# Reordering ScalarE's work in a fused attention and quantized feed-forward block, and moving weight sums between its stages

### Which function is being tuned?

```python
def _quant_weight(w):
    scale = jnp.mean(jnp.abs(w)) + EPS
    wq = jnp.clip(jnp.round(w / scale), -1.0, 1.0)
    return (wq, scale)

def _quant_act(x):
    s = jnp.max(jnp.abs(x), axis=-1, keepdims=True) / 127.0 + EPS
    xq = jnp.clip(jnp.round(x / s), -128.0, 127.0)
    return (xq, s)

def _qlinear(x, w):
    wq, ws = _quant_weight(w)
    xq, xs = _quant_act(x)
    y = jnp.einsum('bsi,oi->bso', xq, wq)
    return y * xs * ws
...
    gate = jax.nn.silu(_qlinear(x, w_gate))
    up = _qlinear(x, w_up)
    return _qlinear(gate * up, w_down)
...
    xn = _layernorm(x, axis=-1)
    x = x + _L0_attn_ref(xn, L0_attn_wq, L0_attn_wk, L0_attn_wv, L0_attn_wo) + _L0_ffn_ref(xn, L0_ffn_w_gate, L0_ffn_w_up, L0_ffn_w_down)
```

### What does the change do?

Three things are altered. In the attention, ScalarE sums 176 pieces instead of 128: the gate weight's and 48 of the down weight, two or three in a unit, each at another step (first, middle, last); the up pieces of VectorE are spread over the steps in the same way, and SyncE's loads of the two kinds alternate by piece. In the first 16 stages five down pieces are summed in each, all by ScalarE, and VectorE's two and the GpSimd loads for them are gone. In each stage ScalarE now makes the first copy after one weight piece instead of two, the second after three instead of four, the third after four; the sums and the down pieces, which stood before and after the third copy, all stand behind it. The load of the first down weight block is also issued ahead of the factors' store and loads. The matmuls are the same.

```diff
@@ -41,8 +41,10 @@
 
 
 ST0 = [sum(n_max(v) for v in range(u)) for u in range(NU + 1)]
-PRE_N = [0] + [2] * 13 + [3] * 2
-PRE0 = [sum(PRE_N[v // NP] for v in range(u)) for u in range(NU + 1)]
+UP_N = [0] + [2] * 13 + [3] * 2
+GD_N = [0, 2] + [3] * 14
+UP0 = [sum(UP_N[v // NP] for v in range(u)) for u in range(NU + 1)]
+GD0 = [sum(GD_N[v // NP] for v in range(u)) for u in range(NU + 1)]
 
 
 def side_step(u):
@@ -50,11 +52,17 @@
     return min(n_max(u) - 1, max(1, n_max(u) // 2))
 
 
-def pre_at(u, s):
-
-    side = (0, 2, 0, 1)[u % NP]
-    n = PRE_N[u // NP]
-    return (n - min(side, n) if s == 0 else 0) + (min(side, n) if s == side_step(u) else 0)
+def up_pieces(u, s):
+
+    at = (side_step(u), n_max(u) - 1, 0) if u % NP == 1 else (0, side_step(u), n_max(u) - 1)
+    at = sorted(at[:UP_N[u // NP]])
+    return [UP0[u] + k for k in range(UP_N[u // NP]) if at[k] == s]
+
+
+def gate_pieces(u, s):
+
+    at = (0, side_step(u), n_max(u) - 1)
+    return [GD0[u] + k for k in range(GD_N[u // NP]) if at[k] == s]
 
 
 BLK = [(u, s) for u in range(NU) for s in range(n_max(u))]
@@ -208,8 +216,8 @@
             for k in range(4):
                 at["w", st + 1, k] = len(at)
         if st < NA:
-            for k in range(6):
-                at["a", 6 * st + k] = len(at)
+            for k in range(5):
+                at["a", 5 * st + k] = len(at)
         for j in down_jobs(st):
             for k in range(2):
                 at["d", j, k] = len(at)
...
@@ -886,7 +892,7 @@
                     shift_parts(w)
             if s == 0 and p == 1 and i + 2 < NT:
                 x_stats(i + 2)
-            for k in range(PRE0[u] + sum(pre_at(u, b) for b in range(s)), PRE0[u] + sum(pre_at(u, b) for b in range(s + 1))):
+            for k in up_pieces(u, s):
                 absum(k)
             if s == side_step(u) and i + 1 < NT:
                 if p == 0:
@@ -979,10 +985,6 @@
         v.memset(rm, 0.0)
         v.wait_ge(d_sxb, 16)
 
-        def absum_down(k):
-            v.wait_ge(d_ab, 16 * (k + 1))
-            v.reduce_sum(wsums[:, 352 + k:353 + k], wpre, axis=AXX, apply_absolute_value=True).then_inc(v_ab)
-
         def hidden(n, k, b, src, order):
 
             v.wait_ge(s_sg, 4 * n + order)
@@ -1047,10 +1049,8 @@
             corner(st, 0, 0, B, 2, 1)
             for j in down_jobs(st - 1)[1:]:
                 down_share(j)
-            if st < NA:
-                absum_down(2 * st)
             if st == NA:
-                v.wait_ge(s_pc, PIECE["a", 95] + 1)
+                v.wait_ge(s_pc, PIECE["a", 79] + 1)
                 v.drain()
                 v.reduce_sum(wred[:, 2:3], wsums[:, 256:384], axis=AXX).then_inc(v_dred)
             if st + 1 < NS:
@@ -1060,8 +1060,6 @@
             corner(st, 2, 1, A, 5, 2)
             for j in down_jobs(st)[:1]:
                 down_share(j)
-            if st < NA:
-                absum_down(2 * st + 1)
             corner(st, 1, 1, C, 6, 3)
             if st == NA:
                 v.wait_ge(t_dsum, 1)
@@ -1208,7 +1206,8 @@
 
         def absum(k):
             s.wait_ge(d_pg, 16 * (k + 1))
-            s.activation(wpg, wpg, AF.Abs, accum_out=wsums[:, k:k + 1]).then_inc(s_abs)
+            col = k if k < 128 else 128 + k
+            s.activation(wpg, wpg, AF.Abs, accum_out=wsums[:, col:col + 1]).then_inc(s_abs)
 
         s.add_instruction(mybir.InstLoadActFuncSet(
             name=s.bass.get_next_instruction_name(), act_func_set_id=6, ins=[], outs=[]))
@@ -1227,7 +1226,7 @@
             weights(u, b)
             for w in last_weighted(st):
                 inverse_sum(w)
-            for k in range(PRE0[u] + sum(pre_at(u, c) for c in range(b)), PRE0[u] + sum(pre_at(u, c) for c in range(b + 1))):
+            for k in gate_pieces(u, b):
                 absum(k)
             if b == 0 and u + 3 < NU:
                 rot_evict(("q", u + 3), 0.125)
@@ -1270,7 +1269,7 @@
         def absum_down(k):
             r = PIECE["a", k]
             s.wait_ge(d_st[r % 3], 16 * (r // 3 + 1))
-            s.activation(stg[r % 3], stg[r % 3], AF.Abs, accum_out=wsums[:, 256 + k:257 + k]).then_inc(s_pc)
+            s.activation(stg[r % 3], stg[r % 3], AF.Abs, accum_out=wsums[:, 304 + k:305 + k]).then_inc(s_pc)
 
         def d_piece(j, k):
             r = PIECE["d", j, k]
@@ -1301,33 +1300,24 @@
             A, n = pair[st % 2], st // 2
             if st + 1 < NS:
                 w_piece(st + 1, 0)
-                w_piece(st + 1, 1)
             keep(st, 0, A, 1)
             if st + 1 < NS:
+                w_piece(st + 1, 1)
                 w_piece(st + 1, 2)
+            keep(st, 1, A, 3)
+            if st + 1 < NS:
                 w_piece(st + 1, 3)
-            keep(st, 1, A, 3)
+            keep(st, 2, pair[3], 4)
             if st % 2:
                 silu(n, 2, 2)
                 silu(n, 1, 3)
             if st < NA:
-                for k in range(3):
-                    absum_down(6 * st + k)
-            for j in down_jobs(st)[:1]:
-                d_piece(j, 0)
-            keep(st, 2, pair[3], 4)
-            if st % 2:
-                silu(n, 3, 4)
-            if st < NA:
-                for k in range(3, 6):
-                    absum_down(6 * st + k)
-            for j in down_jobs(st)[:1]:
-                d_piece(j, 1)
-            for j in down_jobs(st)[1:]:
+                for k in range(5):
+                    absum_down(5 * st + k)
+            for j in down_jobs(st):
                 d_piece(j, 0)
                 d_piece(j, 1)
-            if st % 2 == 0:
-                silu(n, 0, 1)
+            silu(n, 3, 4) if st % 2 else silu(n, 0, 1)
 
         def y_load(n):
 
@@ -1417,13 +1407,17 @@
             i, p = u // NP, u % NP
             if p == 0 and i + 2 < NT:
                 x_load(i + 2)
-            for k in range(PRE0[u], PRE0[u + 1]):
-                if k:
-                    y.wait_ge(s_abs, k)
-                y.dma_start(wpg, pre_src(wg_d, k)).then_inc(d_pg, 16)
-                if k:
-                    y.wait_ge(v_abs, k)
-                y.dma_start(wpu, pre_src(wu_d, k)).then_inc(d_pu, 16)
+            for c in range(3):
+                k = GD0[u] + c
+                if k < GD0[u + 1]:
+                    if k:
+                        y.wait_ge(s_abs, k)
+                    y.dma_start(wpg, pre_src(wg_d, k) if k < 128 else pre_down(k - 128)).then_inc(d_pg, 16)
+                k = UP0[u] + c
+                if k < UP0[u + 1]:
+                    if k:
+                        y.wait_ge(v_abs, k)
+                    y.dma_start(wpu, pre_src(wu_d, k)).then_inc(d_pu, 16)
             if u >= 2:
                 a_store(u - 2)
             if p == 2 and i + 1 < NT:
...
@@ -1492,8 +1486,8 @@
                 for k in range(4):
                     stage_load(("w", st + 1, k), w_src(st + 1, k))
             if st < NA:
-                for k in range(6 * st, 6 * st + 6):
-                    stage_load(("a", k), pre_down(k))
+                for k in range(5 * st, 5 * st + 5):
+                    stage_load(("a", k), pre_down(48 + k))
             if st == NA:
                 y.wait_ge(v_dred, 1)
                 y.dma_start(partd_d.ap().rearrange("o (p t) -> (o p) t", t=1), wred[:, 2:3]).then_inc(d_dred, 16)
...
@@ -1521,11 +1508,20 @@
             off = ((r % 2) * 7 + DFORM[HSWEEPS[k]]) * 16384 + half * 8192
             y.dma_start(wdb[n % 3], wdq_d.ap()[:, off:off + 8192]).then_inc(d_wb[n % 3], 16)
 
+        y.wait_ge(d_wdq, 32 * NS)
+        y.wait_ge(t_p, 7 * NS)
+        weight_load(0)
+        y.wait_ge(v_fT, 1)
+        y.dma_start(f_d.ap().rearrange("o (p t) -> (o p) t", t=128), rowt[:]).then_inc(d_fT, 16)
+
+        def factor_load(g):
+            y.dma_start(fb[:, (g % 2) * 512:(g % 2) * 512 + 512],
+                        f_d.ap()[:, 512 * g:512 * g + 512].broadcast_to([128, 512])).then_inc(d_fb[g % 2], 16)
+
         y.wait_ge(d_fT, 16)
         factor_load(0)
         factor_load(1)
-        y.wait_ge(d_wdq, 32 * NS)
-        for n in range(112):
+        for n in range(1, 112):
             if n in (28, 56):
                 y.wait_ge(v_hs, vector_rounded(n // 28 * 32 - 1))
                 factor_load(n // 28 + 1)
@@ -1606,13 +1602,6 @@
             g.wait_ge(v_rd, 3 * st + order)
             g.tensor_tensor(gt[k], gt[k], sxb[:, b * 1024:(b + 1) * 1024], ALU.mult).then_inc(p_gm)
 
-        def pre_load(k):
-            if k:
-                g.wait_ge(v_ab, k)
-            g.dma_start(wpre, pre_down(96 + k)).then_inc(d_ab, 16)
-
-        g.wait_ge(s_g0, 4)
-        pre_load(0)
         g.wait_ge(d_sxb, 16)
         for st in range(NS):
             n = st // 2
@@ -1624,8 +1613,6 @@
                 h_store(n, 0, 1)
             for j in down_jobs(st - 1)[1:]:
                 forms_store(j)
-            if st < NA:
-                pre_load(2 * st + 1)
             if st % 2 == 0:
                 gate_scale(st, 2, 1, 2)
                 gate_scale(st, 1, 1, 3)
@@ -1634,8 +1621,6 @@
```

(6 more changed lines are left out.)

### Where does the old version spend its time?

The page is one execution under the profiler, slowest core; times in us unless marked ns, Lnnn a source line. Parts: engine busy times, 40 slices in busy tenths (PEclk is TensorE's granted clock), DMA queues, the critical chain, the costliest instruction groups (busy, mean ns, idle before and its releaser), DMA issues.

```text
span 4895.4 us, 62202 instructions; the slowest of 8 cores (4843.8 to 4895.4 us)
## 1 busy us (share of the span) xinstructions
PE 4023.0 (82%) x20779; PEld 1637.9 (33%) x20886; DVE 2847.6 (58%) x3031; ACT 2242.3 (46%) x2428; POOL 1130.2 (23%) x958
## 2 busy tenths in 40 slices
PE   2577777777877876998888999999899959898879
PEld 1222222222222221443333444444344414343334
DVE  1455665666666663135555788787788762525241
ACT  1244444454555554016776787877787720000000
POOL 2222221211111110001112223222223222534330
PEclk7778898899998988999999999999999979899989
DMA  9244333322222255758887666666666576988775
GB/s 142 61 136 123 113 93 105 100 90 78 73 74 77 78 115 134 244 198 237 250 252 213 195 202 209 206 209 185 193 206 201 177 252 210 263 228 239 214 222 181
DMA packets 368041, 829.37 MB, mean 169 GB/s; under 512 B 58450, under 2 KB 218484, under 8 KB 347124
## 3 DMA queue, kind: packets, MB, share of 16 engines
q1 hardware_dynamic: 277972, 590.47, 41.0%
q0 software_dynamic: 71328, 201.35, 14.4%
q10 hardware_dynamic: 18432, 33.56, 2.5%
HBM read 699.43 MB, written 146.82 MB: 173 GB/s over the span
## 4 chain that ended last, share of the span: by engine, by line
PE 37%; DMA 25%; DVE 11%; ACT 9%; issue 7%; ACTq 5%; DVEq 3%; POOL 1%; POOLq 0%; SPq 0%
PE pair L648 10%; PE pair L739 9%; DMA arena<-wuT 7%; DMA arena<-wgT 5%; ACTq L1251 4%; DMA y<-arena 4%; DMA arena<-wdT 4%; PE pair L475 4%; PE pair L628 3%; DVE mx L817 3%; ACT arena L1250 3%; PE pair L542 2%; DMA arena<-h_s 2%; ACT arena L1252 2%; PE pair L528 2%
## 5 line engine op out<-in xcount | busy, mean ns | idle before, releaser
L648 PE MATMUL pair<-arena 128*128 128x512 f16 x7168 | 1591.5, 384 | 135.2 <-ACT arena L1294 133.7
L648 PEld LDWEIGHTS pair<-arena 128*128 128x128 f16 x7168 | 704.0, 99 | 1022.3 <-issue 215.3
L739 PE MATMUL pair<-arena 128*128 128x512 fp8e4 x3584 | 814.3, 391 | 141.3 <-ACT arena L1355 76.0
L1199 ACT ACTIVATE arena<-pair 128x1024 bf16<-128x1024 f32 x544 | 550.6, 1020 | 513.9 <-PE pair L532 513.4
L1250 ACT ACTIVATE arena<-arena,magv,wsinv 128x1024 f32<-128x1024 f32 x384 | 473.0, 1232 | 538.6 <-DMA arena<-wuT 185.8
L817 DVE TENSOR_REDUCE mx<-pair 128x2 f32<-128x1024 f32 x384 | 466.7, 1223 | 161.7 <-PE pair L500 156.7
L739 PEld LDWEIGHTS pair<-arena 128*128 128x128 f16 x3584 | 356.3, 100 | 599.2 <-issue 203.2
L1252 ACT ACTIVATE arena<-arena,nmagv 128x1024 f16<-128x1024 f32 x384 | 441.0, 1148 | 27.5 <-issue 1.4
L528 PE MATMUL pair<-arena 64*128 64x512 bf16 x1088 | 232.4, 420 | 230.5 <-ACT arena L1188 132.3
L1009 DVE TENSOR_TENSOR arena<-pair,arena 128x1024 f32<-128x1024 f32 x192 | 234.4, 1221 | 309.9 <-PE pair L648 187.0
L1355 ACT ACTIVATE arena<-pair 128x1024 f32<-128x1024 f32 x32 | 32.7, 1023 | 806.6 <-DMA y<-arena 476.6
(11 more groups left out here) (133 smaller groups left out, 4466.7 us busy)
## 6 DMA issues: line engine op xcount, KB each, us to landing
arena<-wgT SPq DMA_DIRECT2D x256, 512.0 KB, 4.2
arena<-wuT SPq DMA_DIRECT2D x256, 512.0 KB, 5.2
arena<-wdT SPq DMA_DIRECT2D x224, 512.0 KB, 5.8
arena<-wdq_s SPq DMA_DIRECT2D x112, 1024.0 KB, 7.4
h_s<-arena POOLq DMA_DIRECT2D x128, 512.0 KB, 6.6
arena<-h_s POOLq DMA_DIRECT2D x128, 512.0 KB, 8.8
arena<-x SPq DMA_DIRECT2D x32, 1024.0 KB, 7.1
y<-arena SPq DMA_DIRECT2D x16, 1024.0 KB, 10.4
```

What stands on the lines that cost most here:

```text
L648: ins = t.matmul(dst[:, e * 512:(e + 1) * 512], w[:, c * 128:(c + 1) * 128], x[:, c * 1024 + e * 512:c * 1024 + (e + 1) * 512], start=firs ...
L739: ins = t.matmul(dst[:, e * 512:(e + 1) * 512], h[:, cc * 256 + e * 128:cc * 256 + (e + 1) * 128], wdb[m % 3][:, c * 512:(c + 1) * 512], s ...
L1199: s.activation(pT[g % 4], both(("exp", u, k)), AF.Exp).then_inc(read(("exp", u, k)))
```

### How long did it take before?

| what | value |
|---|---|
| time of the kernel before, 2 runs | 4911.0 us median (4891.14 to 4930.87) |
| the profiled execution | 4896.93 us, span of its slowest core 4895.4 us |
| spans of the 8 cores | 4843.8 to 4895.4 us, mean granted clock 0.918 to 0.923 |
| PE busy | 4023.0 us, 82% of the span |
| DVE busy | 2847.6 us, 58% |
| ACT busy | 2242.3 us, 46% |
| POOL busy | 1130.2 us, 23% |
| gate/up matmuls (L648) | 7168, busy 1591.5 us, PE idle ahead of them 135.2 us |

### What happened to the run time?

Change in run time: -4.7%.

The changed kernel takes 4658.2 us (median of 11 runs, 4652.0 to 4864.8) against 4887.0 us for the kernel before (10 runs): a ratio of 0.953, 95% interval 0.950 to 0.956.

A forecast was written before the change was run, and what follows sets the result against it. The prediction took TensorE to set the pace in the gate/up stages, losing time mostly to ScalarE's copies. Its terms, 55 + 35 + 30 = 120 us off 4911, gave 4790 us, with 8 chances in 10 for 4715 to 4865 us.

The forecast's parts named there:

- The attention, forecast 30 us shorter: Attention: spreading the paired sums over the steps gains 60 us and gives back 30 us, 30 us net.
- The step that failed: Attention: TensorE waits 125.2 us in 34 waits for the query copy behind a pair of sums; 60 us counted as gained.
- more sums and short units: Attention: 48 more ScalarE sums, 59 us, mostly hidden in its waiting; in short units three loads of about 5 us do not fit.
- the 30 us given back: Attention: the loss counted against the 60 us gained, for 48 more sums on ScalarE and for short units.
- The first 16 stages, forecast 55 us shorter: Gate/up stages that also sum: 66 us idle because sums wait for down-weight loads ahead of a copy; 55 us expected back.
- Its premise that no load of a sum would stand ahead of a copy: Stages that also sum: copies start within about a microsecond of their sweep's end, with no sum's load ahead.
- The later stages, forecast 35 us shorter: The 48 stages after those with sums: 64 us of TensorE idle time, of which the new order returns 35 us.
- the danger: Later stages: down pieces come late, so VectorE's share waits and may hold back its corner, needed by the last sweep.
- The earlier load of the first down block: First down weight block's load, issued earlier: claimed to be worth nothing.
- The strongest way to the other side: Attention: a load waited for ahead of every query copy, 60 us longer; late down pieces stall the last sweep; kernel 4920 us.
- the base: Whole kernel: the starting time of 4911 us from which the expected 120 us were taken off.

### Why was the prediction wrong in its size and in one sign?

The forecast was 120 us less, 4790 us; measured were 229 us less, 4658 us. The way was right, the size was not.

The main cause of the gain is in the attention: before the change, ScalarE and VectorE each summed pieces of the gate and up weights in pairs at one step through a single buffer, and both stood for the load of the second piece with work for TensorE behind them. With the sums spread over the steps and nothing else changed, the attention fell from 1941 to 1761 us (of the 229 us of the whole change, 172 us lie in the attention). With the sums left in pairs and the later loads dropped it fell to 1699 us, so the wait for the load was the cost, not the sums.

**The attention, forecast 30 us shorter, became 172 us shorter.** This term missed, and with it the range. The step that failed took TensorE's wait for the query copy, 125.2 us, as all there was to win, counted half of it, and took 30 us off again for more sums and short units. Three things stood against it. First, the stall had two holders. VectorE's pairs stood at the same time as ScalarE's, hidden behind them: with the gate sums alone spread the attention fell by 21 us and TensorE's waits moved to the row maxima (151 us, from 78 us), with the up sums alone by 27 us. A table of waits names only the releaser that came last, so what the second holder would cost by itself is not in it. Secondly, the clock: in the stall that was looked at, 7.7 us of idle TensorE were followed by pairs of matmuls of 0.61 us instead of 0.39 us at a granted clock of 0.50 (1.2 GHz), and in the whole attention of core 0 TensorE was busy 45 us less for the same matmuls as the mean clock rose from 0.86 to 0.91. The forecast had no term for it. Thirdly, the 48 added sums, priced inside the 30 us given back, cost about 8 us (1769 us, against 1761 us with both kinds spread and none added): ScalarE had more than enough waiting to take them in.

**The first 16 stages, forecast 55 us shorter, became 79 us shorter.** The place was right, the reason only in part. The forecast gave it all to the copies' new order. With the old order put back and five sums a stage kept, these stages still fell from 519 to 458 us; the order brought the last 18 us (to 440). The 61 us came from sums that left the stages, and most of it from their loads: with all eight sums kept and the loads of three cut, the stages fell from 520 to 474 us. A stage had twelve loads of 512 KB, with the DMA engines busy 80% of the time (237 GB/s), and now has nine; the prediction never counted these bytes. Of the 79 us, 57 us are less idle time of TensorE, of which the new order gave 14 us, so that the nearness to the forecast's 55 us is luck; the other 23 us are less busy time for the same matmuls, as the mean granted clock rose from 0.93 to 0.98 (means of the 8 cores); the forecast had no term for that. Its premise that no load of a sum would stand ahead of a copy held only within a stage: the first copy of a stage stands behind the five sums of the stage before it, and TensorE still waits 25 us for copies there (80 us before).

**The later stages, forecast 35 us shorter, became 27 us longer.** The sign was wrong. The prediction did name the danger, down pieces that come late for VectorE and hold back its corner, but priced it below the gain. Against the changed kernel with the old order put back, the new order saved 14 us of waits for the copies there (56.8 to 42.5 us, means of the 8 cores) and made 30 us of new ones for the corner (1.9 to 32.0 us), while VectorE waited 153 instead of 27 us for ScalarE (one core of each). That is 16 us more idle time, and TensorE was also busy 9 us longer for the same matmuls: 25 us in all. So the new order of copies and weight pieces brings nothing over all 64 stages: 1681.8 us with it, 1675.1 us without.

**The earlier load of the first down block, forecast at nothing, cannot be told from nothing**: the gap before the down product is 35.5 us against 36.0 us.

**The strongest way to the other side** (a load waited for ahead of each query copy) did not come about: TensorE's waits for the query copy fell from 34 to 14 in number.

A small part of the miss is the base: the forecast started from 4911 us, a median of two runs, while ten runs give 4887 us.

### What carries over to other kernels?

Look for two uses of one buffer at the same place of an in-order engine: the second waits for a whole load, whatever the engine's busy share says, and what stands behind it waits too. (The Trainium skill, "TensorE: Matmul & The Clock Gate", "Architectural detail: the array is 16× 32×32, not 1× 128×128", calls ScalarE's and VectorE's queues strictly first in, first out; the timeline agrees, a query copy of 0.58 us that stood behind two sums while ScalarE idled 3.70 us for the second one's load.) When two engines do this at once, undo both: in the units where each was tried, either alone shows a seventh or a fifth of the gain (20 or 27 of 143 us), under 1% of the kernel's time, so a trial of one might have thrown the idea away. And when work is moved back in one engine's order, count what the other engines wait for from it, not only what it lets go ahead.

### What did the runs show of the hardware that was not expected?

- The clock's share in a gain from shorter waits: 45 of 176 us in the attention of core 0, with a fall of the granted clock from 1.00 to 0.50 seen across 7.7 us of idle TensorE, and 23 of 79 us in the stages that also sum.
- ScalarE took 48 more sums of 1.24 us (60 us of work) into the attention for about 8 us.
- Three of twelve loads of 512 KB fewer in a stage gave 46 us in the stages to the down sum, with the DMA engines at a mean of 80% busy before. They did not have to be full for ScalarE to stand 50 us in 360 us for its down pieces.
